# Scan with its weights kept in PSUM and its keys corrected a step later, and a closing stage without its copy

**Trace summary.** One profiled execution on the slowest core, in us unless ns is written; L12 is line 12 of the kernel. 1 busy time (PEld: TensorE's weight loads), 2 busy tenths in 40 slices (PEclk: granted clock), 3 DMA queues, 4 the chain that ended last, 5 costly groups with the idle time before them and its releaser, 6 DMA issues. The chain is left out here.

```text
span 6521.5 us, 122596 instructions
## 1 busy us (share of the span) xinstructions
PE 5833.2 (89%) x33868; PEld 3321.9 (51%) x33868; DVE 4089.2 (63%) x9905; ACT 2995.0 (46%) x6773; POOL 1822.1 (28%) x1778
## 2 busy tenths in 40 slices
PE   8799999999954999998999799999899898888677
PEld 4222222222222566666555466666455465666566
DVE  6788888888634666665222466666333233888787
ACT  2177777777710566665111366666211122222266
POOL 2100000000023566665111366666221100222155
PEclk9799999999966999999999899999899998999888
DMA  7656555565423000001111101001212155323332
GB/s 226 144 80 89 76 88 82 81 89 74 65 81 104 26 30 29 29 29 52 52 48 35 43 29 31 29 29 31 84 55 63 43 184 186 83 83 83 89 97 81
DMA packets 517552, 477.87 MB, mean 73 GB/s; under 512 B 65308, under 2 KB 435792, under 8 KB 515408
## 3 DMA queue, kind: packets, MB, share of 16 engines
q1 hardware_dynamic: 517456, 476.74, 31.1%
HBM read 315.74 MB, written 160.01 MB: 73 GB/s over the span
## 5 line engine op out<-in xcount | busy, mean ns | idle before, releaser
L491 DVE TENSOR_REDUCE co_neg_max<-co_row_ps 128x1 f32<-128x1024 f32 x1024 | 1217.0, 1220 | 265.9 <-PE co_row_ps L387 262.7
L460 ACT ACTIVATE co_probs<-co_col_ps 128x512 f32<-128x512 f32 x2048 | 1117.6, 597 | 420.4 <-PE co_col_ps L404 394.0
L404 PE MATMUL co_col_ps<-co_q,co_k 99*128 99x512 bf16 x2048 | 706.7, 382 | 9.4 <-ACT co_probs L460 6.6
L387 PE MATMUL co_row_ps<-co_k,co_q 96*128 96x512 bf16 x2048 | 632.7, 391 | 33.5 <-DMA co_k<-qk_parts 26.7
L1067 POOL TENSOR_TENSOR wa_probs<-wa_probs,wa_recip 128x512 f32<-128x512 f32 x512 | 522.2, 1041 | 465.9 <-DVE wa_recip L1108 465.9
L1096 DVE CUSTOM_DVE_ANT_0 wa_sim<-wa_s_ps,wa_mask 128x256 f32<-128x256 f32 x1024 | 376.7, 415 | 403.0 <-PE wa_s_ps L927 383.1
L988 ACT ACTIVATE wa_probs<-wa_sim,wa_low 128x256 f32<-128x256 f32 x1024 | 510.9, 501 | 193.3 <-DVE wa_low L1096 193.3
L413 PE MATMUL co_o_ps<-co_probs,co_v 128*32 128x512 f32 x4096 | 545.7, 605 | 57.6 <-DVE co_o_sb L514 54.2
L404 PEld LDWEIGHTS co_col_ps<-co_q,co_k 99*128 99x128 bf16 x2048 | 195.3, 96 | 656.5 <-ACT co_probs L460 431.3
L1341 ACT ACTIVATE gf_ge<-gf_g_ps,gf_bias 128x512 f32<-128x512 f32 x192 | 131.8, 687 | 824.3 <-PE gf_g_ps L1315 824.3
L896 PE MATMUL wa_qk_ps<-wa_w,wa_hT 128*128 128x512 f32 x1024 | 483.5, 616 | 1.0 <-ACT wa_hT L977 1.0
(11 more groups left out here) (216 smaller groups left out, 10086.8 us busy)
## 6 DMA issues: line engine op xcount, KB each, us to landing
co_q<-qk_parts SPq DMA_DIRECT2D x384, 128.0 KB, 8.7
co_k<-qk_parts SPq DMA_DIRECT2D x384, 128.0 KB, 11.3
qk_parts<-pj_split SPq DMA_DIRECT2D x96, 256.0 KB, 2.8
rec<-tp_recs SPq DMA_DIRECT2D x16, 1028.0 KB, 7.0
ts_rc<-rec SPq DMA_DIRECT2D x64, 257.0 KB, 2.7
values<-pj_v SPq DMA_DIRECT2D x64, 256.0 KB, 3.6
co_v<-values SPq DMA_DIRECT2D x32, 512.0 KB, 13.6
wa_xr<-x SPq DMA_DIRECT2D x128, 128.0 KB, 2.0
```

Source lines behind the costliest of these rows:

```text
L387: mm = pe.matmul(row_ps[u % 2][:, half], q1[p][0:ROWS, h, qt * P:(qt + 1) * P], k1[p][0:ROWS, h, half * CH:(half + 1) * CH], start=True, s ...
L404: pe.matmul(col_ps[pos % 3][:], k2[p][0:K2, h, kt * P:(kt + 1) * P], q2[p][0:K2, h, qc * CH:(qc + 1) * CH], start=True, stop=True).then_in ...
L460: act.activation(probs[m % 4][:, h], col_ps[place(m, h) % 3][:], ACT.Exp, scale=float(EA) ** -0.5).then_inc(col_read, 1)
L491: ve.tensor_reduce(neg_max[p][:, u:u + 1], row_ps[u % 2][:].rearrange("r a n -> r (a n)"), AXX, ALU.max, negate=True).then_inc(maxed, 1)
```

**Timings so far.**

| what | value |
|---|---|
| median of three runs | 6516.03 us (6512.47 to 6516.5) |
| the profiled execution's own time | 6523.31 us, span 6521.5 us |
| PE busy in the span | 5833.2 us (89%) |
| DVE busy | 4089.2 us (63%) |
| ACT busy | 2995.0 us (46%) |
| POOL busy | 1822.1 us (28%) |
| mean granted TensorE clock | 0.949 |
| DMA | 477.87 MB, 73 GB/s over the span |

**Task.**

```python
# end of the attention layer, then a layer norm of x + out in the kernel
attn = softmax(scores); out = einsum('bhqk,bhke->bhqe', attn, v); out = out @ proj_w.T + proj_b
...
def step(carry, inp):                       # one step of the scan
    W1c, b1c = carry
    xq, xk, xv, et = inp                    # 16 tokens; et: learning rates
    Z1 = xk @ W1c + b1c
    grad = _ln_fused_l2_bwd(Z1, xv - xk, gw, gb)
    Attn = jnp.tril(xq @ jnp.swapaxes(xk, -1, -2))
    b1_bar = b1c - jnp.tril(et) @ grad
    Z1_bar = xq @ W1c - et * Attn @ grad + b1_bar
    last_eta = et[:, :, -1, :, None]
    W1n = W1c - jnp.swapaxes(last_eta * xk, -1, -2) @ grad
    b1n = b1c - (last_eta * grad).sum(-2, keepdims=True)
    return ((W1n, b1n), xq + _ln(Z1_bar, gw, gb))
```

**Modification.** In the core of attention, the sums are gathered into 128 x 16 tiles by small DMAs, inverted there by VectorE, and written out as reciprocals. In `cl` the reciprocals are loaded, VectorE multiplies straight from the spread product in PSUM in place of ScalarE's copy and GpSimd's multiplication, and ScalarE applies the norm.

In `tp`, products of each step's keys with the keys of the step before are formed, masked per sequence, and stored as `cross`. In the scan, the weights accumulate in four PSUM banks that both heads share (a head has 256 columns of each); the updates use only the 32 rows of their sequences, at four row positions; ScalarE copies the weights to SBUF, four copies per head and step; key products of a step use the weights of the step before, and one matmul with `cross` and the newest gradient corrects them. The bias row is no longer added on TensorE: GpSimd adds it after ScalarE has copied the products from PSUM. VectorE's operations of the two heads alternate.

Attention core and the stage that closes it:

```diff
                 for h in range(4):
+                    sp.dma_start(total[qc][32 * h:32 * h + 32], o_sb[qc][32 * h + EA:32 * h + EA + 1]
+                                 .rearrange("j (r f) -> j r f", f=EA)).then_inc(gathered[qc], 16)
+                for h in range(4):
                     sp.dma_start(feats[EA * h:EA * (h + 1)], o_sb[qc][32 * h:32 * h + EA]).then_inc(stored[qc], 16)
-                    sp.dma_start(sums_out.rearrange("b h n -> (b h) n")[bass.ds(t * 4 + h, 1), qc * CH:(qc + 1) * CH],
-                                 o_sb[qc][32 * h + EA:32 * h + EA + 1]).then_inc(stored[qc], 16)
+
+            def store_recip(t, k, qc):
+                sp.wait_ge(recip_done, t * 2 + qc + 1)
+                sp.sem_inc(passed, 1)
+                sp.dma_start(recips_out.rearrange("b g q r f -> (b g) q r f")[bass.ds(t, 1), qc]
+                             .rearrange("x r f -> (x r) f"), recip[qc][:]).then_inc(recip_out[qc], 16)
 
...
+            def invert(t, qc):
+                ve.wait_ge(gathered[qc], t * 64 + 64)
+                if not (isinstance(t, int) and t == 0):
+                    ve.wait_ge(recip_out[qc], t * 16)
+                ve.reciprocal(recip[qc][:], total[qc][:]).then_inc(recip_done, 1)
...
 
             def load(t, k, p):
-                sp.wait_ge(recip_done, t + 1)
                 sp.wait_ge(hT_done, t * DC + DC)
+                sp.wait_ge(share_mm, t * DC + DC)
                 sp.sem_inc(passed, 1)
-                sp.dma_start(total[p][:], sums[k, :, p * CH:(p + 1) * CH]).then_inc(h_in[p], 16)
+                for g in range(QUADS):
+                    sp.dma_start(recip[p][4 * g:4 * g + 4], recips[k, g, p].rearrange("(h r) f -> h (r f)", h=4)
+                                 ).then_inc(h_in[p], 16)
                 sp.dma_start(h[p][:], heads[k].rearrange("(c r) n -> r c n", r=P)[:, :, p * CH:(p + 1) * CH]
                              ).then_inc(h_in[p], 16)
...
-                pe.wait_ge(recip_done, t + 3)
+                pe.wait_ge(h_in[p], k * 80 + 80)
                 for c in range(DC):
-                    pe.wait_ge(share_done, t * DC + c + 1)
+                    pe.wait_ge(hT_done, t * DC + c + 1)
                     pe.matmul(share_ps[p][c][:], spread[:, 8 * c:8 * c + 8].rearrange("h x e -> h (x e)"),
                               recip[p][:], start=True, stop=True).then_inc(share_mm, 1)
...
-
-            def copy_share(t, k, p):
-                for c in range(DC):
-                    act.wait_ge(share_mm, t * DC + c + 1)
-                    act.wait_ge(hT_done, t * DC + DC)
-                    act.copy(share[p][:, c], share_ps[p][c][:]).then_inc(share_done, 1)
-
-            pipelined(act, NC, [(copy_share, 0)])
+            act.sem_inc(normed, 2 * TPC)
+
+            def norm(t, k, p):
+                act.wait_ge(offset_done, t + 1)
+                act.wait_ge(stored[p], k * 16 + 16)
+                for a in range(TPC):
+                    act.activation(out[p][:, a], res[p][:, a], ACT.Identity, bias=offset[p][:, a:a + 1],
+                                   scale=rstd[p][:, a:a + 1]).then_inc(normed, 1)
+
+            pipelined(act, NC, [(norm, 2)])
 
         @blk.gpsimd
         def _(pool):
             pool.sem_inc(xb_done, 2)
-            pool.sem_inc(hT_done, 2 * DC)
             for p in range(2):
                 pool.sem_inc(stored[p], 16)
...
+            def divide(t, k, p):
+                ve.wait_ge(h_in[p], k * 80 + 80)
+                ve.wait_ge(y_mm, t * 2 + 2)
+                for c in range(DC):
+                    ve.wait_ge(share_mm, t * DC + c + 1 + 2 * DC)
+                    ve.tensor_tensor(hT[p][:, c], h[p][:, c], share_ps[p][c][:], ALU.mult).then_inc(hT_done, 1)
...
 
-            def norm(t, k, p):
+            def offsets(t, k, p):
                 ve.wait_ge(rstd_done, t + 1)
-                ve.wait_ge(stored[p], k * 16 + 16)
-                for a in range(TPC):
-                    ve.tensor_scalar(out[p][:, a], res[p][:, a], mv[p][:, a, 0:1], rstd[p][:, a:a + 1],
-                                     ALU.subtract, ALU.mult).then_inc(normed, 1)
-
```

Projection ahead of the scan:

```diff
+                    pe.wait_ge(ct_done, t * 4 + i + 1)
                     for j in range(2):
                         for h in range(HC):
                             lo = (2 * i + j) * P
                             mm = pe.matmul(g_ps[i][:, j, h], kqT[p][:, h, lo:lo + P], kqT[p][:, HC + h, lo:lo + P],
                                            start=True, stop=True)
+                    mm.then_inc(gram_mm, 1)
+                for i in range(2):
+                    pe.wait_ge(ct_done, t * 4 + i + 3)
+                    for j in range(2):
+                        for h in range(HC):
+                            lo = (2 * i + j) * P
+                            if lo:
+                                earlier = kqT[p][:, h, lo - P:lo]
+                            else:
+                                earlier = kqT[p if isinstance(t, int) and t == 0 else 1 - p][:, h, CH - P:CH]
+                            mm = pe.matmul(g_ps[i][:, j, h], earlier, kqT[p][:, h, lo:lo + P], start=True, stop=True)
                     mm.then_inc(gram_mm, 1)
 
...
                 for i in range(2):
-                    ve.wait_ge(gram_mm, t * 2 + i + 1)
+                    ve.wait_ge(gram_mm, t * 4 + i + 1)
                     ve.scalar_tensor_tensor(
                         out=recs[p][:, 2 * i:2 * i + 2, D + HC:],
                         in0=g_ps[i][:].rearrange("r a h n -> r a (h n)"), scalar=1.0, in1=wide_coef,
+                        op0=ALU.add, op1=ALU.mult).then_inc(ct_done, 1)
+                for i in range(2):
+                    ve.wait_ge(gram_mm, t * 4 + i + 3)
+                    ve.scalar_tensor_tensor(
+                        out=crs[p][:, 2 * i:2 * i + 2].rearrange("r a h n -> r (a h) n"),
+                        in0=g_ps[i][:].rearrange("r a h n -> r (a h) n"), scalar=1.0,
+                        in1=same[:].rearrange("r (x n) -> r x n", x=1).to_broadcast([P, 2 * HC, P]),
                         op0=ALU.add, op1=ALU.mult).then_inc(ct_done, 1)
```

Scan:

```diff
         power = st.sb("power", [P, 1])
+        share = st.sb("share", [P, 1])
+        w0 = st.sb("w0", [P, HC, SQ, P])
         kqc = [st.sb(f"kqc{i}", [P, 2 * HC, P]) for i in range(2)]
         kqp = [st.sb(f"kqp{i}", [P, 2 * HC * 4, 2 * 32]) for i in range(2)]
         rc = [st.sb(f"rc{i}", [P, REC]) for i in range(2)]
...
+            for q in range(4):
+                mm = pe.matmul(w_ps[q][:].rearrange("r h a g -> r (h a g)"), idf[:],
+                               w0[:].rearrange("r h a g -> r (h a g)"), start=True, stop=False,
+                               skip_group_check=True)
+            mm.then_inc(w_init, 1)
+
+            def products(h):
+
+                def fn(u, k, p):
+                    pe.wait_ge(kq_spread, u + 1)
+                    pe.wait_ge(w_done[h], 4 if early(u, 1) else u * 4)
+                    if not early(u, 1):
+                        pe.wait_ge(d[h], u * OPS - OPS + 1)
+                    last = isinstance(u, int) and u == NS
+                    if not last:
+                        for half in range(SQ):
+                            for q in range(4):
+                                mm = pe.matmul(k_ps[h][32 * q:32 * q + 32, :],
+                                               kqp[p][:, h * 4 + q, half * 32:half * 32 + 32], ws[h][:, SQ * q + half],
+                                               start=(half == 0), stop=(early(u, 1) and half == SQ - 1))
+                        if early(u, 1):
+                            mm.then_inc(z_mm[h], 1)
+                    if not early(u, 1):
+                        if not early(u, 2):
+                            pe.wait_ge(q_read[h], u - 1)
+                        for half in range(SQ):
+                            for q in range(4):
+                                mm = pe.matmul(q_ps[h][32 * q:32 * q + 32, 0],
+                                               kqp[p][:, (HC + h) * 4 + q, half * 32:half * 32 + 32],
+                                               ws[h][:, SQ * q + half], start=(half == 0), stop=False)
+                        mm.then_inc(p_mm[h], 1)
+                return fn
+
+            def spend(h):
+
+                def fn(t, k, p):
+                    if outside(t):
+                        return
+                    last = isinstance(t, int) and t == NS - 1
                     pe.wait_ge(d[h], t * OPS + OPS)
-                    for i in range(2):
...
+                    if not last:
+                        pe.wait_ge(crs_in[1 - p], (k + p) * 16 + (16 if p == 0 else 0))
+                        pe.matmul(k_ps[h][:], crs[1 - p][:, h * P:(h + 1) * P], grad[h][:], start=False, stop=True
+                                  ).then_inc(z_mm[h], 1)
+                        pe.wait_ge(xk_in[p], k * 16 * B + 16 * B)
+                        pe.wait_ge(w_done[1 - h], t * 4 + (8 if h == 1 else 4))
```

(189 more changed lines are left out.)

245 lines of the change are left out of this document (104 added, 141 removed).

**Estimate beforehand.** It took fixed-order waits among TensorE, VectorE and ScalarE to bound the scan, and TensorE or VectorE the closing stage. 6516 - 180 (scan) - 120 (closing stage) + 35 (projection) = 6251, put at 6260 us; range 6180 to 6350.

**After the run.** New time over old: 0.9762, so faster.

The changed kernel takes 6360.97 us (median of four, 6358.89 to 6365.44) against 6516.26 us measured beside it: ratio 0.9762, 95% interval 0.9746 to 0.9779. It is 155 us faster; 6260 us was predicted, with 6180 to 6350 us as the range.

A forecast was written before the change was run, and what follows sets the result against it.

The forecast's parts named there:

- The scan's term, 180 us: Scan: a step falls from 9.53 to 6.7 us, saving 180 us over 64 steps (120 to 215).
- the gradient's ring: Scan: waits from gradient through key products and normalisation back to gradient; without updates and additions, about 5 us.
- the foreseen step: Scan: one step was to take 6.7 us, since all engines wait in fixed order.
- the scan's sum: Scan, per step: 5.5 us of TensorE, five to six each of VectorE and ScalarE, taken as 6.7 us.
- ScalarE's copies have a step's slack: Scan: ScalarE's weight copies, with a step's slack, were to stay off the gradient's ring; no separate size given.
- The row groups: Scan: TensorE's updates in row groups were to take 0.8 us per head instead of 2.05 us.
- The named danger: Scan: row groups don't overlap, updates wait for copies; 12 us step, 160 us added, about 6590 us; chance of slower 0.04.
- the second half of it: Scan: updates wait in turn for ScalarE's eight copies a step, as both heads share PSUM banks; part of 12 us step.
- The closing stage's term, 120 us: Attention's closing stage: a chunk falls from 16.7 us to 8 to 10 us, TensorE or VectorE bound, saving 120 us.
- The projection's term, 35 us added: Projection before the scan: as many Gram products again, 31.1 us of TensorE plus waits, adding 35 us.
- Attention's core: Core of attention: should stay as it is, the small reciprocals being far from its bound.

**Why the prediction failed on the size.**

The direction was right and the time was not: 6361 us instead of 6260 us, 11 us outside the range. The kernel is faster because of the closing stage of attention, which fell from 245.1 to 93.8 us. With that stage and the attention core changed alone, and scan and projection left as they were, the kernel took 6374 us, against 6361 us with everything and 6516 us before.

**The scan's term, 180 us, was the wrong one; 36 us came.** The prediction put a step at 6.7 us, from TensorE's, VectorE's and ScalarE's work and the gradient's ring (a chain of waits that comes back to its start). It was 9.05 us. The sum had no line for SyncE, the engine that issues the scan's DMAs. A step issues thirteen of them, in fixed order: two loads of keys and queries, rates, eight loads of key rows at about 0.48 us each (3.85 us together), cross, and the store. Two things came of it:

- SyncE's own time is longer than the foreseen step. Thirteen issues and the gaps between them take 7.96 us when SyncE waits for nothing; this was seen where nothing but the order of the loads was changed. In the changed kernel SyncE waits only 56.9 us in 460 us, about 1.1 us of a 9.05 us step.
- The rest is a ring through SyncE. The key load for a step stands behind the row loads, and those wait for TensorE's last product of an earlier step. One round, two steps long, goes: last product, row loads' issue, cross, store, key load and 1.95 us until ScalarE can take it, ScalarE's spreading copy, its weight copies, TensorE's updates.

Of the 2.35 us a step that the prediction missed, 1.3 us (7.96 - 6.7) are the first by this estimate and 1.1 us the second. In the kernel before, the same eight loads took SyncE 3.84 us too:

```profile
5600.52 3.84 SPq L1836 DMA_DIRECT2D ts_xkm<-xk  x8
```

There they were hidden: the step was 9.63 us on the average, and SyncE waited 169.3 us in 550 us for TensorE's products. The change itself added two issues a step, the load of `cross` and a second one for keys and queries.

The runs show it. Without the row loads (the updates then multiply old keys) the kernel took 6208 us, 153 us less, and a step 6.46 us. With the eight loads issued but carrying 64 bytes each it took 6331 us: 123 of those 153 us are there without the bytes, and are the price of issuing. With nothing changed but that keys are issued ahead of the row loads it took 6297 us, 64 us less, and a step 7.98 us: the ring was gone and SyncE's own time was left. With the row loads gone, 6.46 us a step against the predicted 6.7 shows that the scan's sum was sound in its total; TensorE and VectorE were busy 5.6 and 5.4 us a step, as foreseen, and ScalarE 4.2 us in place of five to six. The scan's missing 144 us are more than the 101 us by which the time was missed; the closing stage, better than foreseen, gave part of that back.

**"ScalarE's copies have a step's slack" failed with it.** The copies of one head stand in ScalarE's fixed order behind the spreading copy, which waits for the keys, and TensorE's updates of the other head wait for them (120.9 us in the scan), since both heads' weights lie in the same four banks. The slack was there in the data and not in the order. With half of the copies left out the kernel took 6335 us, 26 us less, and ScalarE still waited 274.3 us in 460 us for keys, so the copies lengthen the ring but don't make it.

**The row groups ran as estimated.** One head's sixteen update records took 0.73 us on TensorE instead of 2.05 us; 0.8 us was predicted from two row groups and four column groups of the kernel before. Behind a stretch of idle TensorE the same sixteen took 1.11 us. The Trainium skill, "TensorE: Matmul & The Clock Gate", section "Measured speedup vs the span model", gives 3.07 times for four row groups of 512 columns. Here it is 2.05 / 0.73 = 2.8 for 128 columns, against full-height updates with as many records. The named danger, that row groups wouldn't overlap, did not come; the second half of it, updates waiting in turn for copies over shared banks, did, behind the loads.

**The closing stage's term, 120 us, was too small: 151 us.** The ring of reciprocal, spreading product, ScalarE's copy, GpSimd's multiplication and VectorE's additions is gone, as foreseen, and TensorE bounds it. But the prediction put a chunk at 8 to 10 us, near what TensorE's work took at its pace of before, 3.77 + 5.92 = 9.69 us. TensorE's busy share rose from 139 of 250 us to 84 of 94 us, and the granted clock of the stretch from 0.67 to 0.96, nearer to the 2.4 GHz level. The chunk's spreading products went from 3.77 to 1.98 us and its projection from 5.92 to 3.72 us, so a chunk takes 5.56 us where nothing is late and 6.28 us on the average. The scan shows the reverse: with TensorE idle for stretches of some 4 us the granted clock fell from 1.00 to 0.85, and one group of key products took 1.08 us instead of 0.64. Without the row loads it was 1.00 again. How much of the scan's loss is this was not separated; with keys issued first the clock was 0.91 and the step still no longer than SyncE's own time.

**The projection's term, 35 us added, held:** 34.3 us in the traces. Of these, 29.1 us lie between the first and the last of the Gram products that both kernels make. Attention's core stayed as it was, as foreseen.

**What to carry to other kernels.**

When a change takes work out of a ring, write down every engine's fixed order for one step, the engine that issues DMAs included, with its issue times and the gaps between them summed, before believing the new bound: here that sum was 7.96 us, above the 6.7 us foreseen for the step; eight loads of 16 rows cost 3.85 us of it, and with 64 bytes each still 3.15 us. A load that another engine needs early must stand ahead of loads that wait for a late event. Where the number of issues is the price, fewer and larger loads should help, or a second issuing engine. Of the latter the Trainium skill, "DMA: Bandwidth & Descriptors", section "Rules for kernel authors", says that it only saves issue time. That time is just what is short here; no run here tried either.

**What the runs showed of the hardware.**

The issue of a small DMA depends little on its size here: in a row of eight one takes 0.39 us with 64 bytes and 0.48 us with 16 KB in 16 rows, and the single load of rates, 257 KB in 128 rows, takes 0.35 us. TensorE's pace went with how well it was fed: in the closing stage the same sixteen projection records took 5.92 us in a stretch with granted clock 0.67, where TensorE stood idle for some 7.5 us in each chunk, and 3.72 us in one with 0.96, where no wait was longer than 1.6 us.
